# Rows over an expert's capacity keep a slot with probability 0, in place of a default output row

**Profile.** One profiled execution on the slowest core, in us unless ns is written; L12 is line 12 of the kernel. 1 busy time (PEld: TensorE's weight loads), 2 busy tenths in 40 slices (PEclk: granted clock), 3 DMA queues, 4 the chain that ended last, 5 costly groups with the idle time before them and its releaser, 6 DMA issues.

```text
span 1271.3 us, 17690 instructions
## 1 busy us (share of the span) xinstructions
PE 1074.8 (85%) x5036; PEld 582.0 (46%) x5036; DVE 933.5 (73%) x1895; ACT 653.5 (51%) x880; POOL 845.2 (66%) x902
## 2 busy tenths in 40 slices
PE   3999999999999999999999999999998974426540
PEld 2556565655554555555555545555554432102110
DVE  5667778778987896968798888889886747507451
ACT  2445554556665665656565666666655543214330
POOL 0026665655777777776777777777777777754675
PEclk9999999999999999989999999999999985658675
DMA  5344334444333334333425243433342111213210
GB/s 129 80 121 121 94 80 110 117 104 100 94 96 90 104 104 99 97 74 89 105 72 123 72 109 86 104 90 89 94 95 57 35 35 40 67 26 84 60 26 0
DMA packets 107270, 107.17 MB, mean 84 GB/s; under 512 B 61300, under 2 KB 86091, under 8 KB 107174
## 3 DMA queue, kind: packets, MB, share of 16 engines
q1 hardware_dynamic: 89766, 102.17, 32.1%
q0 software_dynamic: 17408, 3.88, 1.8%
HBM read 42.20 MB, written 27.69 MB: 55 GB/s over the span
## 4 chain that ended last, share of the span: by engine, by line
PE 56%; DVE 20%; issue 9%; another core or an unknown queue 7%; ACT 4%; POOL 1%; DMA 1%; SPq 1%; DVEq 0%; POOLq 0%; ACTq 0%
PE p_u L576 13%; PE p_st L560 8%; PE p_sm L546 8%; PE p_st L563 7%; DVE mx L942 7%; PE p_misc L637 4%; PE p_misc L534 4%; PE p_misc L513 3%; PE p_misc L652 3%; PE p_misc L591 2%; PE p_sm L652 1%; POOL out L1293 1%; DVE b_p L1097 1%; ACT xh L747 1%
## 5 line engine op out<-in xcount | busy, mean ns | idle before, releaser
L1293 POOL DMA_INDIRECT out<-b_o,b_ix x288 | 303.3, 1053 | 147.8 <-issue 63.7
L942 DVE TENSOR_REDUCE mx<-p_sm 128x1 f32<-128x1024 f32 x252 | 307.2, 1219 | 102.7 <-PE p_sm L546 96.7
L764 ACT ACTIVATE pT<-p_st 128x1024 f32<-128x1024 f32 x256 | 262.4, 1025 | 218.8 <-PE p_st L563 186.5
L1282 POOL DMA_INDIRECT slots<-rows,idx x256 | 268.0, 1047 | 141.6 <-issue 83.7
L576 PE MATMUL p_u<-pT,vv 128*64 128x512 f32 x1024 | 262.9, 613 | 0.0
L546 PE MATMUL p_sm<-sK,mQ 128*128 128x512 f32 x504 | 180.6, 440 | 30.5 <-DVE mx L942 21.3
L560 PE MATMUL p_st<-mQ,sK 128*128 128x512 f32 x512 | 180.4, 434 | 10.4 <-ACT pT L764 8.0
L563 PE MATMUL p_st<-mR,sR 72*128 72x512 f32 x512 | 163.3, 400 | 0.0
L546 PEld LDWEIGHTS p_sm<-sK,mQ 128*128 128x128 f32 x504 | 81.2, 191 | 137.1 <-issue 81.4
L560 PEld LDWEIGHTS p_st<-mQ,sK 128*128 128x128 f32 x512 | 85.6, 193 | 101.2 <-issue 67.5
L563 PEld LDWEIGHTS p_st<-mR,sR 72*128 72x128 f32 x512 | 98.5, 192 | 23.2
(11 more groups left out here) (181 smaller groups left out, 1519.4 us busy)
## 6 DMA issues: line engine op xcount, KB each, us to landing
mQ<-hi SPq DMA_DIRECT2D x64, 256.0 KB
b_in<-slots SPq DMA_DIRECT2D x72, 132.0 KB
b_x<-slots SPq DMA_DIRECT2D x72, 128.0 KB
sK<-hi SPq DMA_DIRECT2D x32, 256.0 KB
sK<-lo SPq DMA_DIRECT2D x32, 256.0 KB
mR<-lo SPq DMA_DIRECT2D x32, 256.0 KB
sR<-hi SPq DMA_DIRECT2D x32, 256.0 KB
out<-o SPq DMA_DIRECT2D x32, 256.0 KB
```

The costliest lines, as they stand in the source:

```text
L764: act.activation(pT[k % 4][:, :], flat(p_st), ACT.Exp).then_inc(exp_done, 1)
L942: dve.tensor_reduce(mx[:, p, j:j + 1], flat(max_place(n, j)), AX.X, ALU.max).then_inc(max_done, 1)
L1282: pool.indirect_dma_start(slots, bass.IndirectOffsetOnAxis(ap=idx[:, p, j:j + 1], axis=0), rows[:, p, j, :], None, bounds_check=SLOTS - 1, ...
L1293: pool.indirect_dma_start(out_rows, bass.IndirectOffsetOnAxis(ap=b_ix[:, o, j:j + 1], axis=0), b_o[:, o, j, :], None, bounds_check=T - 1, ...
```

**Old kernel.**

- median of 3 runs: 1269.79 us (1262.57 to 1270.97)
- the profiled execution: its time, its span: 1273.2 us, 1271.3 us
- mean granted TensorE clock: 0.927 of full speed
- busy: TensorE, VectorE: 1074.8 us (85%), 933.5 us (73%)
- busy: GpSimd, ScalarE: 845.2 us (66%), 653.5 us (51%)
- HBM read, written: 42.20 MB, 27.69 MB
- chain that ended last, by engine: PE 56%; DVE 20%; issue 9%; another core or an unknown queue 7%; ACT 4%; POOL 1%

**Reference program.**

```
h = tok(x)                                              # (32, 1024, 64)
h = layernorm(h + attn(h))
T, E = 32768, 8;  C = ceil(1.25 * T / E)                # 5120
probs = softmax(h @ gate_w + gate_b);  idx = argmax(probs);  prb = probs[idx]
pos = (cumsum(one_hot(idx), axis=0) * one_hot(idx)).sum(-1) - 1
kept = pos < C
hmid = relu(x_e @ w1[e] + b1[e]);  y_e = hmid @ w2[e] + b2[e]
y = nan_to_num(y_e[pos] * (prb * kept))
out = layernorm(h + y)
```

**Patch.** The region of an expert has room for all tokens, and every row goes to a slot. The probability that travels with it is multiplied by 0 where its place is over the capacity. The second root, the default rows and their 32 stores are gone. GpSimd's steps for the window are dealt out anew. Ahead of the stores of chunk `LAST`, GpSimd waits for all earlier output stores. Names of the table's packing grow with the region.

```diff
-REGION = -(-CAP // UNIT) * UNIT + UNIT
+REGION = T + UNIT
...
-            def store_default(n, p):
-                sp.wait_ge(o0_ready, n + 1)
-                sp.dma_start(out[n, :, :].rearrange("(p j) d -> p j d", j=NT), o0[:, p, :, :])\
-                    .then_inc(o0_stored[p], 16)
...
             def probability(n, p):
                 dve.wait_ge(ex_ready, n + 1)
                 gate_step(n, 7, dve.tensor_reduce(se[:, :], ex[:, :, :], AX.X, ALU.add))
-                after(dve, scattered[p], ...)
-                dve.reciprocal(rows[:, p, :, D], se[:, :]).then_inc(prob_ready, 1)
+                dve.reciprocal(pr[:, :], se[:, :])
...
-                table(dve.scalar_tensor_tensor(out=t_cnt[:, :], in0=p_cnt, scalar=float(CAP), in1=c_base[:, :],
-                                               op0=ALU.min, op1=ALU.add))
+                table(dve.tensor_tensor(t_cnt[:, :], p_cnt, c_base[:, :], ALU.add))
...
-                gate_step(n, 8, dve.tensor_scalar(far[:, :, :], p_pos, float(CAP), FAR,
-                                                  ALU.is_gt, ALU.mult))
-                dve.tensor_tensor(pa[:, :, :], p_pos, far[:, :, :], ALU.add).then_inc(pos_read, 1)
+                gate_step(n, 8, dve.scalar_tensor_tensor(out=kp[:, :, :], in0=p_pos, scalar=float(CAP),
+                                                         in1=oh[:, :, :], op0=ALU.is_le, op1=ALU.mult))
+                dve.tensor_tensor(pa[:, :, :], p_pos, per_column(c_slot0[:, :], E), ALU.add)\
+                    .then_inc(pos_read, 1)
                 dve.wait_ge(pos_read, n + 1)
-                gate_step(n, 9, dve.tensor_tensor(pb[:, :, :], pa[:, :, :],
-                                                  per_column(c_slot0[:, :], E), ALU.add))
-                gate_step(n, 10, dve.tensor_tensor(pc[:, :, :], pb[:, :, :], oh[:, :, :], ALU.mult))
-                gate_step(n, 11, dve.tensor_reduce(si[:, :], pc[:, :, :], AX.X, ALU.add))
+                gate_step(n, 9, dve.tensor_tensor(pc[:, :, :], pa[:, :, :], oh[:, :, :], ALU.mult))
+                gate_step(n, 10, dve.tensor_reduce(si[:, :], pc[:, :, :], AX.X, ALU.add))
+                gate_step(n, 11, dve.tensor_reduce(kept[:, :], kp[:, :, :], AX.X, ALU.add))
+                after(dve, scattered[p], of_parity(n - 2, p, 16 * NT) if n >= 2 else 0)
+                dve.tensor_tensor(rows[:, p, :, D], kept[:, :], pr[:, :], ALU.mult).then_inc(prob_ready, 1)
...
             def norm_rows(n, p):
-                counted(n, 2, pool.tensor_scalar(vr[:, :], vs[:, :], 1.0 / D, None, ALU.mult))
...
-                counted(n, 3, pool.tensor_copy(rows[:, p, :, D + 1], c_tok[:, :]))
-
-            def second_root(n):
-                counted(n, 4, pool.tensor_scalar(ve[:, 1, :], ve[:, 0, :], EPS, None, ALU.mult))
-                counted(n, 5, pool.tensor_tensor(ve[:, 1, :], ve[:, 1, :], vr[:, :], ALU.add))
-                counted(n, 6, pool.tensor_tensor(rst2[:, :], ve[:, 1, :], c_half[:, :], ALU.pow))
-
-            def default_rows(n, p):
-                ...
-                pool.tensor_tensor(o0[:, p, :, :], uc[:, :, 0:D], per_token(rst2[:, :], D), ALU.mult)\
-                    .then_inc(o0_ready, 1)
-                counted(n, 7, pool.tensor_scalar(c_tok[:, :], c_tok[:, :], float(S), None, ALU.add))
+                counted(n, 2, pool.tensor_scalar(rows[:, p, :, D + 1], rows[:, p, :, D + 1], float(2 * S), None,
+                                                 ALU.add))
...
             def spread_out(c, tiles=range(NT)):
                 o = c % NOUT
                 pool.wait_ge(b_o_ready, c + 1)
-                for p in range(2 if 0 in tiles else 0):
-
-                    pool.wait_ge(o0_stored[p], 16 * ((IMAGE[c] + 2 - p) // 2))
+                if c == LAST and 0 in tiles:
+
+                    for i in range(NOUT):
+                        pool.wait_ge(b_scattered[i], 16 * NT * len(range(i, LAST, NOUT)))
...
-                    scatter(b - 2, par, range(5))
+                    scatter(b - 2, par, range(4))
                     residual(b - 1, 1 - par)
-                    scatter(b - 2, par, range(5, NT))
+                    scatter(b - 2, par, range(4, NT))
                     norm_root(b - 1)
-                    spread_out(done, range(2))
+                    spread_out(done, range(5))
                     norm_rows(b - 1, 1 - par)
-                    spread_out(done, range(2, 5))
-                    second_root(b - 1)
-                    spread_out(done, range(5, 7))
-                    default_rows(b - 1, 1 - par)
-                    spread_out(done, range(7, NT))
+                    spread_out(done, range(5, NT))
```

More of the change, by code:

```diff
@@ L48 @@
 CHR = 2 * UNIT
-REGION = -(-CAP // UNIT) * UNIT + UNIT
+REGION = T + UNIT
 DUMMY = E * REGION
 SLOTS = DUMMY + UNIT
-BIG = float(1 << 18)
-PACK = 1 << 16
+BIG = float(1 << 19)
+PACK = 1 << 19
 NC = (NB * S // UNIT + E) // 2
@@ L151, in build @@
         vs = sb("vs", [P, NT])
-        ve = sb("ve", [P, 2, NT])
-        vr = sb("vr", [P, NT])
+        ve = sb("ve", [P, NT])
         rstd = sb("rstd", [P, NT])
-        rst2 = sb("rst2", [P, NT])
         lg = sb("lg", [P, NT, E])
@@ L166, in build @@
         acc = sb("acc", [P, E], BF16)
-        far = sb("far", [P, NT, E])
+        kp = sb("kp", [P, NT, E])
+        kept = sb("kept", [P, NT])
+        pr = sb("pr", [P, NT])
         pa = sb("pa", [P, NT, E])
-        pb = sb("pb", [P, NT, E])
         pc = sb("pc", [P, NT, E])
@@ L173, in build @@
         rows = sb("rows", [P, 2, NT, ROW])
-        o0 = sb("o0", [P, 2, NT, D])
         t_cnt = sb("t_cnt", [P, E], U32)
@@ L278, in build @@
         table_ready = sem("table_ready")
-        o0_stored = [sem(f"o0_stored{i}") for i in range(2)]
         scattered = [sem(f"scattered{i}") for i in range(2)]
@@ L314, in build @@
         prob_ready = sem("prob_ready")
-        o0_ready = sem("o0_ready")
         c_loaded = [sem(f"c_loaded{i}") for i in range(NBUF)]
@@ L419, in load_chunk @@
                     at.append((named & (PACK - 1)).with_bounds(min_val=0, max_val=DUMMY))
-                    e.append((named >> 16).with_bounds(min_val=0, max_val=E - 1))
+                    e.append((named >> 19).with_bounds(min_val=0, max_val=E - 1))
                 if c == 0:
@@ L466, in step @@
                     load_patches(b + 3, 1 - par)
-                if has(-1) and has(0):
-                    store_default(b - 1, 1 - par)
             def rounds(alone):
@@ L473, in rounds @@
                     load_chunk(c)
-                    if c == LAST:
-                        store_default(NB - 1, (NB - 1) % 2)
             run_windows(step, rounds)
-            for p in range(2):
-                sp.wait_ge(o0_stored[p], 16 * NB // 2)
             for r in range(NOUT):
@@ L1011, in probability @@
                 gate_step(n, 7, dve.tensor_reduce(se[:, :], ex[:, :, :], AX.X, ALU.add))
-                after(dve, scattered[p], of_parity(n - 2, p, 16 * NT) if not isinstance(n, int) or n >= 2
-                      else 0)
-                dve.reciprocal(rows[:, p, :, D], se[:, :]).then_inc(prob_ready, 1)
+                dve.reciprocal(pr[:, :], se[:, :])
             steps = [0]
@@ L1235, in _ @@
             pool.wait_ge(const_set, 2)
-            PS = 7
+            for p in range(2):
+                pool.tensor_scalar(rows[:, p, :, D + 1], c_tok[:, :], float((p - 2) * S), None, ALU.add)\
+                    .then_inc(pool_set, 1)
+            pool.wait_ge(pool_set, 4)
+            PS = 2
             def residual(n, p):
@@ L1253, in norm_root @@
                 wait_apart(pool, vs_ready, n + 1)
-                counted(n, 1, pool.tensor_scalar(ve[:, 0, :], vs[:, :], 1.0 / D, EPS, ALU.mult, ALU.add))
-                pool.tensor_tensor(rstd[:, :], ve[:, 0, :], c_half[:, :], ALU.pow).then_inc(rstd_ready, 1)
+                counted(n, 1, pool.tensor_scalar(ve[:, :], vs[:, :], 1.0 / D, EPS, ALU.mult, ALU.add))
+                pool.tensor_tensor(rstd[:, :], ve[:, :], c_half[:, :], ALU.pow).then_inc(rstd_ready, 1)
             def norm_rows(n, p):
-                counted(n, 2, pool.tensor_scalar(vr[:, :], vs[:, :], 1.0 / D, None, ALU.mult))
-                if not isinstance(n, int) or n >= 2:
+                pool.wait_ge(rstd_ready, n + 1)
+                if n >= 2:
                     pool.wait_ge(scattered[p], of_parity(n - 2, p, 16 * NT))
                 pool.tensor_tensor(rows[:, p, :, 0:D], uc[:, :, 0:D], per_token(rstd[:, :], D), ALU.mult)
-                counted(n, 3, pool.tensor_copy(rows[:, p, :, D + 1], c_tok[:, :]))
-            def second_root(n):
-                counted(n, 4, pool.tensor_scalar(ve[:, 1, :], ve[:, 0, :], EPS, None, ALU.mult))
-                counted(n, 5, pool.tensor_tensor(ve[:, 1, :], ve[:, 1, :], vr[:, :], ALU.add))
-                counted(n, 6, pool.tensor_tensor(rst2[:, :], ve[:, 1, :], c_half[:, :], ALU.pow))
-            def default_rows(n, p):
-                if not isinstance(n, int) or n >= 2:
```

(8 more changed lines are left out.)

**After the run.** Run time went down by 2.9%.

The changed kernel took 1233.15 us (median of 10 runs, 1229.88 to 1236.64), the kernel before on the same chips 1271.67 us: a ratio of 0.9712, 95% interval 0.9688 to 0.9736. The ratio compares fast runs alone, so it is not quite the quotient of the two medians. The medians are 38.5 us apart, where 7.8 us were forecast.

What follows compares the result with a forecast made beforehand. TensorE was taken to set the pace while attention runs. From 1269.8 us: 5.4 less at the end, 2 more for VectorE, 2 back from earlier GpSimd, some 2 more where GpSimd ran late: 1262 us, range 1240 to 1277.

Steps and rivals of the forecast that it cites:

- What the change takes from GpSimd is nearly all off the path, zero for the loop: Loop: about 170 us of GpSimd work over 32 images goes, nearly all off the path; 2 us lost, 2 regained.
- TensorE can gain only the 15 us in which it idles from 700 to 1030 us: Attention stretch: TensorE is busy 314.76 of 330 us, its matmuls unchanged, so only the 15 us idle could be gained.
- During the burst at the end the others crawl: End: during GpSimd's burst of row stores, loads and ScalarE crawl, with four activations of a chunk some 5 us apart.
- VectorE's added operations cost about nothing: Each window: a reduction and small product add about 0.25 us, 8 us if all counted; a fifth, 2 us, taken.
- The first burst starts 5.4 us sooner and brings the first chunk of the last table as much sooner, and the end with it: End: without default rows ahead, the burst starts at 1078.3, not 1083.69 us; the last table's first chunk gains nearly 5.4.
- The other side: Rows over capacity have real stores; wait and backlog behind long bursts cost over 5.4 us: 1284 us; slower by >1%: 0.12.
- No engine waits for the default rows' stores: Loop: the 32 stores of 256 KB for default rows go, and no engine waits for them.

**Why the prediction was wrong.**

The main cause of the outcome: before the change, GpSimd issued trains of six indirect stores, about 1.28 us apart, in nearly every window of one image. In eight of 20 such trains VectorE waited 2.3 to 4.1 us, about until the train was over, for signals of TensorE whose matmuls had ended 2 to 4 us earlier, and ScalarE had such waits too; TensorE then waited for VectorE's row maxima, and behind six of the eight its granted clock fell to 0.50 for a while. Between 300 and 1000 us the waits that no recorded instruction explains (the profile's "remote") were 44.0 us before and 1.0 us after. The change removed the work that kept GpSimd late and dealt its stores out anew, so that the trains of six are gone. That the order of the stores decides is shown by runs that changed it alone; how a train holds the signals back is not shown.

- **"What the change takes from GpSimd is nearly all off the path, zero for the loop": wrong, and the step that failed.** I weighed GpSimd by what waits for its results. Its load on others does not appear there. The loop gave 37.9 us up to the last image's window, the whole measured gain: 23.2 us of TensorE's idle time, and 14.7 us of its busy time for the same matmuls at a higher granted clock. With nothing taken away and only the residual addition moved up between the stores, the kernel before ran at a ratio of 0.972; the change is at 0.971. With all the work taken away but the stores in the old order it was 0.987. So in these runs the order is worth more than the work.
- **"TensorE can gain only the 15 us in which it idles from 700 to 1030 us": not a bound, and used wrongly.** Idle time leaves out the clock. From the window of image 10 to that of the last image TensorE idled 31.1 us of 701.9 before, and the same work became 35.7 us shorter: 22.9 us less idle and 12.8 us less busy, with the granted clock at 0.98 before and 1.00 after. And I let none of the idle time be gained, without asking what ended it: VectorE's row maxima, held up by waits that the profile puts down to "remote". The list of waits before already had 27.6 us of them in front of one instruction.
- **"During the burst at the end the others crawl": right as seen, but kept to the end.** The same thing stood in the loop, in shorter trains. Had I carried it there, the eight long waits of VectorE alone would have put 27.6 us in question.
- **VectorE's added operations cost about nothing: right as far as it shows.** The new rule alone, with all default work kept, was at 1.0025 (0.998 to 1.007).
- **"The first burst starts 5.4 us sooner and brings the first chunk of the last table as much sooner, and the end with it": half right.** Counted from the VectorE instruction that opens the last image's window, the burst starts 9.4 us sooner and that chunk leaves 5.7 us sooner. But GpSimd then waits 5.88, 0.60 and 8.00 us for later chunks where it had waited 5.77 and 3.27 us, and the last store comes 251.7 us on as against 251.5. The end gained nothing. Why the later chunks come late was not tested; unexplained waits of ScalarE stand there too, of up to 17.05 us behind the first burst after the change.
- **The other side, "rows over capacity now fill units and their stores are real, 1284 us": did not happen.** The indirect stores carry 17.12 MB in place of 3.88, and with the old rule put back into the changed kernel the ratio was 0.9685 (0.9644 to 0.9725).
- **"No engine waits for the default rows' stores": not enough.** GpSimd's program does wait for them, though the list of waits before has no time in front of it. With the new rule and without those stores the ratio was 0.9887, with them 1.0025. So they cost about 1.4% there. The parts do not add up to the whole: the residual addition moved alone gained 2.8%, the plain stores left out 1.4%, GpSimd's work and the plain stores taken away with the old order kept 1.3%, the whole change 2.9%. That they relieve the same waits would explain it, and is not shown.

What stays open: by what path a train of stores holds back TensorE's signals. "SBUF — State Buffer" of the Trainium skill (section "SBUF: two separate sides") says that VectorE and GpSimd share a port pair that one of them can hold for a whole instruction, and that ScalarE waits for nobody there. The shared port does show: before the change 9 of 21 additions `lb` of the gate took 1.06 us in place of 0.23, beside a GpSimd product of 1.05 us. But it does not explain the gain. After the change the next operation but one, `ld`, took 1.53 us in 11 of 23 cases, beside the same product, and the two operations together grew from 16.8 to 24.6 us while the kernel became faster. The late signals were TensorE's, and ScalarE waited for them as well (9.7 us ahead of `pT` before).

**What to carry to other kernels.**

Look in the list of waits for releases that nothing explains, and lay them beside GpSimd's timeline; if they end about when GpSimd leaves off a row of indirect stores, break the row with work that is there anyway. In the changed kernel trains of four and five stores 1.28 us apart left 1.0 us of such waits; with eight output stores in a row it had 32.7 us. The number is no sure limit: with the addition moved and at most five in a row 25.1 us were left. Moving that one addition by two stores was worth as much as the whole change, which deletes a seventh of GpSimd's busy time. An engine off the chain of waits can still be the one that sets the time.

**What the runs showed of the hardware.**

- During a dense train of GpSimd's indirect stores, signals of TensorE to VectorE and ScalarE can come late, although no data of theirs depend on the stores. In one window VectorE's instruction started 3.5 us after the matmuls that it reads had ended. Increments of TensorE's semaphores over 2 us late: 28 from 300 to 1000 us before, none after.
- A GpSimd operation of 0.13 us between two stores does not prevent it (36.7 us of unexplained waits, ratio 1.0036), one of 1058 ns prevents most of it (9.1 us, 0.9879). The addition of about 1.3 us in the same place leaves 25.1 us at a ratio of 0.972.
- Such a wait costs more than its length. In the same window TensorE was busy 0.51 of 2 us, and in the 4 us behind it the granted clock was 0.72 and 0.50.
- Rows out of bounds cost GpSimd as much as others: a slot store took 1047 ns on average before and 1033 ns after.
- After the bursts the last chunks still show such waits, in the changed kernel:

```profile
1058.20 0.69 ACT L785 ACTIVATE b_yT<-p_sm,b_w 128x512 f32<-128x512 f32 x1 [17.05 <-remote]
```

  GpSimd's burst of 16 output stores from 1036.41 us ended 1.5 us before it, at 1056.7 us. A shorter train there was not tried.
